# Routing of a mixture of experts: logits from the raw residual, a ratio of two in place of the softmax, index tables from the stage before

### Which function is being tuned?

```python
x = x + _L0_xattn_ref(ctx_1024, ctx_1024, _layernorm(x, axis=-1), mask, ...)
x = x + _L0_attn_ref(_layernorm(x, axis=-1), past_states, ...)
x = x + _L0_ffn_ref(_layernorm(x, axis=-1), gate_w, w1, b1, w2, b2)
return x

def _layernorm(x, axis=-1, eps=1e-05):
    m = jnp.mean(x, axis=axis, keepdims=True)
    v = jnp.var(x, axis=axis, keepdims=True)
    return (x - m) / jnp.sqrt(v + eps)

def _L0_ffn_ref(h, gate_w, w1, b1, w2, b2):       # 14 experts, D 512, F 1024
    x = h.reshape(Bb * Ss, Dd)
    logits = x @ gate_w.T
    probs = jax.nn.softmax(logits, axis=-1)
    top2_p, top2_i = jax.lax.top_k(probs, 2)
    w = top2_p / jnp.maximum(top2_p.sum(-1, keepdims=True), 1e-10)
    hh = jnp.einsum('nd,edf->nef', x, w1) + b1
    hh = jax.nn.gelu(hh, approximate=False)
    all_out = jnp.einsum('nef,efd->ned', hh, w2) + b2
    n = jnp.arange(x.shape[0])
    out0 = all_out[n, top2_i[:, 0]]
    out1 = all_out[n, top2_i[:, 1]]
    moe_out = w[:, 0:1] * out0 + w[:, 1:2] * out1
    return jnp.clip(x + moe_out, -100.0, 100.0).reshape(Bb, Ss, Dd)
```

### What does the change do?

The index tables move to GpSimd's program of the self-attention stage. The logits are products of the transposed raw residual with gate weights from which their mean over the channels is subtracted (the sum comes from a product with ones); the normalisation's factor is applied to the difference of the two best logits, whose exponential gives both shares. The normalised tokens are written after the choice, the shares are computed after the selection matrix of the first job, and their transposition comes after the first gather. The copies of the transposed residual go from VectorE to ScalarE in two halves. Four matmul calls into an unused bank are added at the end of the self-attention's PE program; in the experts' stage the filling calls before the routing go, and those after the logits are two in place of three.

```diff
--- before.py
+++ after.py
@@ -97,10 +97,13 @@
         w2_in = [sem(f"w2_in{b}") for b in range(2)]
         with ExitStack() as mem:
             cross_attention(nc, Buffers(nc, mem), sem, a, ident, ones, xres, wr, past, rk, past_ready)
-        with ExitStack() as mem:
-            self_attention(nc, Buffers(nc, mem), sem, a, ident, ones, xres, wr, past, rk, past_ready, w1_in, w2_in, gw, b1, gate_in)
-        with ExitStack() as mem:
-            experts(nc, Buffers(nc, mem), sem, a, ident, ones, xres, out, wr, past, rk, w1_in, w2_in, gw, b1, gate_in)
+        with ExitStack() as late:
+            tables = Tables(Buffers(nc, late), sem)
+            with ExitStack() as mem:
+                self_attention(nc, Buffers(nc, mem), sem, a, tables, ident, ones, xres, wr, past, rk, past_ready,
+                               w1_in, w2_in, gw, b1, gate_in)
+            with ExitStack() as mem:
+                experts(nc, Buffers(nc, mem), sem, a, tables, ident, ones, xres, out, wr, past, rk, w1_in, w2_in, gw, b1, gate_in)
 
 
 class Buffers:
@@ -112,6 +115,24 @@
 
     def ps(self, name, shape, dt=F32):
         return self.mem.enter_context(self.nc.psum_tensor(name, shape, dt))
+
+
+class Tables:
+
+
+    def __init__(self, mem, sem):
+        self.iota = mem.sb("iota", [P, NE])
+        self.count_to = mem.sb("count_to", [P, P])
+        self.row_no = mem.sb("row_no", [P, 1])
+        self.ready = sem("tables")
+
+    def gpsimd(self, pool):
+        pool.iota(self.iota[:], [[1, NE]], base=0, channel_multiplier=0,
+                  allow_small_or_imprecise_dtypes=True).then_inc(self.ready, 1)
+        pool.iota(self.count_to[:], [[1, P]], base=0, channel_multiplier=0,
+                  allow_small_or_imprecise_dtypes=True).then_inc(self.ready, 1)
+        pool.iota(self.row_no[:], [[0, 1]], base=0, channel_multiplier=1,
+                  allow_small_or_imprecise_dtypes=True).then_inc(self.ready, 1)
 
 
 class Norm:
@@ -129,6 +150,10 @@
         self.ready = sem(f"{name}_ready")
 
     def vector(self, dve, link):
+        self.scales(dve, link)
+        self.apply(dve)
+
+    def scales(self, dve, link):
         for t in range(QT):
             link(dve.bn_stats(self.stats[:, t, :], self.x[:, t, :]))
             link(dve.bn_aggr(self.mv[:, t, :], self.stats[:, t, :]))
@@ -140,6 +165,8 @@
         link(dve.tensor_tensor(self.tmp[:], self.tmp[:], self.ve[:], ALU.mult))
         link(dve.tensor_scalar(self.tmp[:], self.tmp[:], -0.5, 1.5, ALU.mult, ALU.add))
         link(dve.tensor_tensor(self.inv[:], self.inv[:], self.tmp[:], ALU.mult))
+
+    def apply(self, dve):
         for t in range(QT):
             dve.tensor_scalar(self.out[:, t, :], self.x[:, t, :], self.mv[:, t, 0:1], self.inv[:, t:t + 1],
                               ALU.subtract, ALU.mult).then_inc(self.ready, 1)
@@ -709,7 +736,7 @@
                 pe.nop()
 
 
-def self_attention(nc, mem, sem, a, ident, ones, xres, wr, past, rk, past_ready, w1_in, w2_in, gw, b1, gate_in):
+def self_attention(nc, mem, sem, a, tables, ident, ones, xres, wr, past, rk, past_ready, w1_in, w2_in, gw, b1, gate_in):
 
     KT = NP * SP_ // P
     KEYS = SP_ // P
@@ -838,6 +865,7 @@
                 part = slice(CT * state, CT * (state + 1))
                 for n in range(2):
                     pool.partition_all_reduce(most[:, n, part], peak[:, n, part], P, RMAX).then_inc(S["most"], 1)
+            tables.gpsimd(pool)
 
         @block.scalar
         def _(act):
@@ -1290,7 +1318,9 @@
             with pe.Else():
                 pe.nop()
             pe.nop().then_inc(S["left"], 1)
-def experts(nc, mem, sem, a, ident, ones, xres, out, wr, past, rk, w1_in, w2_in, gw, b1, gate_in):
+            for _ in range(4):
+                pe.matmul(bank[:, 3], ones[:], ones[:][:, None, :].to_broadcast([P, CT, P]), start=True, stop=True)
+def experts(nc, mem, sem, a, tables, ident, ones, xres, out, wr, past, rk, w1_in, w2_in, gw, b1, gate_in):
 
     HALF = P // 2
     PAIRS = NE // 2
@@ -1307,7 +1337,7 @@
     h = mem.sb("c_h", [P, QT, D])
     ht = mem.sb("c_ht", [P, CT, SQ])
     b2 = mem.sb("b2", [NE, D])
-    iota = mem.sb("iota", [P, NE])
+    iota, count_to, row_no = tables.iota, tables.count_to, tables.row_no
     prob = mem.sb("prob", [P, QT, NE])
     share = mem.sb("share", [P, QT, NE])
     share_t = mem.sb("share_t", [NE, SQ])
@@ -1316,8 +1346,7 @@
     whichf = mem.sb("whichf", [P, QT, 8])
     pick = mem.sb("pick", [P, QT, 2, NE])
     one = mem.sb("one", [P, QT, 4])
-    count_to = mem.sb("count_to", [P, P])
-    row_no = mem.sb("row_no", [P, 1])
+    gwc = mem.sb("gwc", [P, CT, NE])
     before = mem.sb("before", [P, P])
     chosen = mem.sb("chosen", [P, QT, BLOCKS, NE])
     place = mem.sb("place", [P, QT, NE])
@@ -1347,7 +1376,7 @@
 
     norm = Norm("cnorm", mem, sem, xres, h)
     S = {n: sem("c_" + n) for n in (
-        "b_in", "iota", "dv", "hT", "hE", "logit", "nmax", "p", "share", "chosen", "counted", "over",
+        "b_in", "dv", "hT", "hE", "gw_sum", "gwc", "logit", "apart", "e2", "share", "chosen", "counted", "over",
         "extra", "sel", "gathered", "backed", "mine", "from", "y_out", "scattered", "shT", "shE",
         "up", "raw0", "raw1", "turn", "gelu", "second", "out", "done")}
     w1v = a["w1"].rearrange("e (t p) f -> e p t f", p=P)
@@ -1355,6 +1384,7 @@
     C_PLACE = 64
     C_COUNT = C_PLACE + QT * NE
     C_LIST = C_COUNT + 2
+    C_SUM = D - NE
 
     def wanted(eng, n):
         at = 2 * UNITS + 2 * n
@@ -1403,22 +1433,15 @@
                 sp.dma_start(out[m * P:(m + 1) * P], total[:, m]).then_inc(S["done"], 16)
             sp.wait_ge(S["done"], 32)
 
-        @block.gpsimd
-        def _(pool):
-            pool.iota(iota[:], [[1, NE]], base=0, channel_multiplier=0,
-                      allow_small_or_imprecise_dtypes=True).then_inc(S["iota"], 1)
-            pool.iota(count_to[:], [[1, P]], base=0, channel_multiplier=0,
-                      allow_small_or_imprecise_dtypes=True).then_inc(S["iota"], 1)
-            pool.iota(row_no[:], [[0, 1]], base=0, channel_multiplier=1,
-                      allow_small_or_imprecise_dtypes=True).then_inc(S["iota"], 1)
-
         @block.scalar
         def _(act):
+            for n in range(2):
+                part = slice(2 * n, 2 * n + 2)
+                act.wait_ge(S["hT"], n + 1)
+                act.activation(ht[:, part], ht_ps[:, part], ACT.Copy).then_inc(S["hE"], 1)
             norm.scalar(act)
-            for m in range(QT):
-                act.wait_ge(S["nmax"], 1)
-                act.activation(prob[:, m], small[:, m * NE:(m + 1) * NE], ACT.Exp, bias=one[:, m, 0:1],
-                               accum_out=one[:, m, 1:2]).then_inc(S["p"], 1)
+            act.wait_ge(S["apart"], 1)
+            act.activation(one[:, :, 1], one[:, :, 0], ACT.Exp).then_inc(S["e2"], 1)
             act.activation(junk[:], ones[:, 0:1], ACT.Gelu)
             act.wait_ge(gate_in, 32)
 
@@ -1472,22 +1495,19 @@
         @block.vector
         def _(dve):
             link = Chain(dve, S["dv"])
-            norm.vector(dve, link)
-            dve.wait_ge(S["hT"], 1)
-            dve.tensor_copy(ht[:], ht_ps).then_inc(S["hE"], 1)
-            dve.wait_ge(S["iota"], 3)
+            dve.wait_ge(gate_in, 32)
+            dve.wait_ge(S["gw_sum"], 1)
+            dve.scalar_tensor_tensor(gwc[:], small[:, None, C_SUM:C_SUM + NE].to_broadcast([P, CT, NE]), -1.0 / D, gw[:],
+                                     ALU.mult, ALU.add).then_inc(S["gwc"], 1)
+            norm.scales(dve, link)
+            dve.wait_ge(tables.ready, 3)
             link(dve.tensor_scalar(before[:], count_to[:], row_no[:, 0:1], None, ALU.is_gt))
             dve.wait_ge(S["logit"], 1)
-            dve.tensor_reduce(one[:, :, 0], small[:, 0:QT * NE].rearrange("p (m e) -> p m e", m=QT), AX, ALU.max,
-                              negate=True).then_inc(S["nmax"], 1)
-
             def each(ap):
 
                 return ap.to_broadcast([P, QT, NE])
 
-            dve.wait_ge(S["p"], QT)
-            link(dve.reciprocal(one[:, :, 2], one[:, :, 1]))
-            link(dve.tensor_tensor(prob[:], prob[:], each(one[:, :, 2:3]), ALU.mult))
+            link(dve.tensor_copy(prob[:], small[:, 0:QT * NE].rearrange("p (m e) -> p m e", m=QT)))
             for m in range(QT):
                 link(dve.max(best[:, m], prob[:, m]))
                 link(dve.max_index(which[:, m], best[:, m], prob[:, m]))
@@ -1497,14 +1517,10 @@
                                        each(whichf[:, :, n:n + 1]), ALU.is_equal))
             for n in range(BLOCKS):
                 dve.tensor_tensor(chosen[:, :, n], pick[:, :, 0], pick[:, :, 1], ALU.add).then_inc(S["chosen"], 1)
-            link(dve.tensor_tensor(one[:, :, 3], best[:, :, 0], best[:, :, 1], ALU.add))
-            link(dve.tensor_scalar(one[:, :, 3], one[:, :, 3], 1e-10, None, ALU.max))
-            link(dve.reciprocal(one[:, :, 3], one[:, :, 3]))
-            for n in range(2):
```

(58 more changed lines are left out.)

### Where does the old version spend its time?

How to read it: one execution, slowest core, us unless ns; L and a number is a source line. 1 busy time by engine, 2 the same in 40 slices (tenths; PEclk the granted TensorE clock), 3 DMA queues, 4 the chain that set the end, 5 groups by cost and what they waited for, 6 DMA issues and landing times. The chain is left out here.

```text
span 1422.2 us, 39424 instructions
## 1 busy us (share of the span) xinstructions
PE 1317.2 (93%) x15646; PEld 691.6 (49%) x15646; DVE 1051.3 (74%) x516; ACT 1027.5 (72%) x1468; POOL 23.3 (2%) x21
## 2 busy tenths in 40 slices
PE   4999999999999799999999999989999899799997
PEld 3555555555555455555555555545464554444443
DVE  4999999999999899999999999822524565421111
ACT  3999999999999799999999999601210773222222
POOL 2000000000000000000000000000200000000000
PEclk8999999999999999999999999999999999899999
DMA  7444444444444354444444444140100300999995
GB/s 258 143 150 140 151 151 140 151 151 140 151 150 142 113 153 150 140 152 151 140 151 151 140 151 150 51 172 30 32 0 0 120 2 2 336 344 397 400 395 215
DMA packets 104389, 222.50 MB, mean 156 GB/s; under 512 B 9726, under 2 KB 10238, under 8 KB 104332
## 3 DMA queue, kind: packets, MB, share of 16 engines
q1 hardware_dynamic: 104332, 221.71, 47.0%
HBM read 221.15 MB, written 0.52 MB: 156 GB/s over the span
## 5 line engine op out<-in xcount | busy, mean ns | idle before, releaser
L488 DVE TENSOR_TENSOR rk<-rk,probs 128x4096 f32<-128x4096 f32 x194 | 858.4, 4425 | 19.3 <-ACT probs L358 12.2
L358 ACT ACTIVATE probs<-sc_three,bias 128x1536 f32<-128x1536 f32 x392 | 607.6, 1550 | 0.0
L557 PE MATMUL sc_one<-qt,kt 32*128 32x256 f32 x1568 | 444.4, 402 | 51.7 <-ACT probs L356 45.7
L557 PE MATMUL sc_three<-qt,kt 32*128 32x256 f32 x4704 | 449.9, 402 | 0.0
L586 PE MATMUL acc<-probs,nat 128*32 128x256 f32 x6272 | 421.4, 386 | 6.1 <-DVE raw L505 6.1
L557 PEld LDWEIGHTS sc_one<-qt,kt 32*128 32x128 f32 x1568 | 261.6, 185 | 236.1 <-ACT probs L356 211.1
L356 ACT ACTIVATE probs<-sc_one,bias 128x512 f32<-128x512 f32 x392 | 272.2, 694 | 16.0 <-PE sc_three L557 10.9
L557 PEld LDWEIGHTS sc_three<-qt,kt 32*128 32x128 f32 x4704 | 277.3, 185 | 0.0
L586 PEld LDWEIGHTS acc<-probs,nat 128*32 128x32 f32 x6272 | 164.0, 109 | 205.0 <-issue 131.3
L866 ACT ACTIVATE rk<-b_bank,brk_c 128x512 f32<-128x512 f32 x16 | 11.0, 686 | 114.7 <-PE b_bank L1106 114.7
L367 ACT ACTIVATE x_junk<-msk 128x256 f32<-128x256 int32 x198 | 84.3, 426 | 0.0
(11 more groups left out here) (259 smaller groups left out, 898.3 us busy)
## 6 DMA issues: line engine op xcount, KB each, us to landing
kt<-in_ctx_k SPq DMA_DIRECT2D x196, 256.0 KB, 2.7
nat<-in_ctx_v SPq DMA_DIRECT2D x196, 256.0 KB, 3.1
w<-in_w SPq DMA_DIRECT2D x16, 2048.0 KB, 18.8
msk<-in_mask_c SPq DMA_DIRECT2D x66, 384.0 KB, 3.1
rk<-in_w SPq DMA_DIRECT2D x10, 2048.0 KB, 18.8
wr<-in_w SPq DMA_DIRECT2D x5, 2048.0 KB, 15.8
past<-in_w SPq DMA_DIRECT2D x5, 2048.0 KB, 18.9
past<-in_past_t SPq DMA_DIRECT2D x1, 2048.0 KB, 16.9
```

Of the source, the lines that this page charges most:

```text
L358: act.activation(probs[:, u % SLOTS, 1:HG], three[:, u % 2], ACT.Exp, bias=bias[:, 1, at]).then_inc(S["exp"], 1)
L488: dve.tensor_tensor(into, into, probs[:, u % SLOTS:u % SLOTS + 2], ALU.add).then_inc(S["den"], 1)
L557: return pe.matmul(out, keys[rows], qt[rows, of], start=True, stop=True, tile_position=(HD * j, 0))
```

### How long did it take before?

| | |
|---|---|
| time, median of 3 runs | 1421.17 us (1420.61 to 1421.64) |
| the profiled execution's own time | 1424.09 us |
| its span in the trace | 1422.2 us |
| busy PE / VectorE / ScalarE / GpSimd | 93% / 74% / 72% / 2% |
| granted TensorE clock, mean | 0.984 |
| jobs of the experts (count of line 1542) | 9 |
| start of the experts' stage in the trace | about 1216.5 us |

### Did it help?

About level: a run takes 0.33% less time than it did.

The changed kernel takes 1415.56 us (median of 6 runs, 1414.74 to 1416.05) against 1420.18 us for the kernel before (6 runs); the ratio is 0.9967, 95% interval 0.9955 to 0.9979, so about 4.6 us are gone. Its profiled execution took 1415.42 us, with a span of 1413.5 us.

What follows compares the result with a forecast made beforehand. Weight transfers at about 397 GB/s were taken to set the pace; about 7 us of routing advance would close the roughly 5.0 us hole, the rest being slack: 1421.2 - 4.9 = 1416.3 us, range 1414.2 to 1418.8.

Steps and rivals of the forecast that it cites:

- its one hole: Expert weight stream, slices from 1260.5 us at 112 and 347 GB/s against 397: about 5.0 us lost.
- The advance of the routing: Experts' stage, path to the first second product: about 7 us sooner, mainly without GpSimd's 12.23 us hold.
- The search for the two best: Routing in the experts' stage: started at 1230.8 us before, expected near 1223 us.
- the weights' sum and centring: Start of the experts' stage, remaining on the path to the two best: about 2 us.
- the scales: Start of the experts' stage, remaining on the path to the two best: 3.3 us (1216.5 to 1219.89).
- The 1 us set apart for ScalarE's table load and copies: Experts' stage, ScalarE ahead of the root: table load and copies estimated at 1 us on the path.
- The added matmuls: End of the stage before: four more matmul calls hold its close by perhaps 1 us.
- The way it could have ended no faster: Added matmuls, slower PE clock and weights' sum eat the advance; first second product after 1264.6 us, about 1422 us total.
- slack behind the transfers: Weight stream: of about 7 us advance the hole needs about 5; the rest brings no time.

### Why the prediction held, and where it was off

The main cause of the 4.6 us is the index tables: GpSimd made them at the start of the experts' stage and was held there for 12.23 us, and all routing waited. Moving them alone, with softmax, logits and filling calls as before, gave 1416.46 us against 1420.54, that is 4.1 us (ratio 0.9970); all the rest of the change without that move gave 1419.06 us (ratio 0.9992, interval 0.9983 to 1.0001).

- **The weight stream sets the end, and its one hole is all there is to win.** It was forecast that some 5.0 us could be won, since the stream of expert weights, about 397 GB/s, stood nearly still once while it waited for the first job's second product to free a buffer; the time was to fall by 4.9 us to 1416.3. The hole went, and the last weights landed 4.45 us sooner, counted from the issue of the first pair's last transfers, here called the start of the stream; the time measured is 1415.56 us against 1420.18, a fall of 4.6. That the time itself lies 0.7 us under the forecast, although less was gained, comes from the kernel before, whose median was 1421.17 us over three runs and is 1420.18 over six. The mechanism is shown by putting delay back: with sixteen useless VectorE instructions on the routing path of the changed kernel, which made it 8.0 us longer, the hole opened again and the kernel took 1421.14 us. The Trainium skill, DMA: Bandwidth & Descriptors, section "Measured", lists 341 GB/s for 1 MB and 425 for 16 MB on a single core, for transfers that GpSimd issues. The 397 GB/s of these back-to-back 2 MB transfers, which SyncE issues, lie between the two.
- **The advance of the routing.** About 7 us were forecast, and the first job's second product came 8.2 us sooner: the term was too small by about a microsecond. The search for the two best was put near 1223 us, which is 10.9 us after the stream's start, and it began 11.05 us after it. That the two agree so closely is luck in part, as the 10.9 us leave out that the stage opened 0.9 us later. From the opening to the search it took 5.7 us where 6.5 had been counted: 1.7 for the weights' sum and centring, 3.4 for the scales (the forecast's 3.3 are 3.4 by its own rows too), 0.6 for the triangle and the copy of the logits. The 1 us set apart for ScalarE's table load and copies cost next to nothing: the load ran beside VectorE's statistics, and VectorE waited 0.37 us for the root, in the kernel before 0.27. The timeline after the change has

```profile
1214.96 0.68 DVE L158 BATCH_NORM_STATS2 cnorm_stats<-xres 128x6 f32<-128x512 f32 x1
...
1215.85 1.28 ACT L176 ACT_TABLE_LOAD   x1
...
1217.38 0.17 DVE L163 RECIPROCAL cnorm_inv<-cnorm_std 128x2 f32<-128x2 f32 x1 [0.37 <-ACT cnorm_std L176]
...
1218.37 0.29 DVE L1504 TENSOR_SCALAR before<-count_to,row_no 128x128 f32<-128x128 f32 x1
```

From the search to the end of the first job's second product it took 33.3 us in place of 33.8, a gain that had been left out.
- **The added matmuls.** They were to hold the stage's close by perhaps 1 us; the stage opened 5.37 us after the stream's start in place of 4.46, so 0.9 us. As the advance exceeded the hole all the same, this hardly shows in the time; the calls alone were not measured.
- **The way it could have ended no faster.** A slower TensorE clock and the longer VectorE path were to eat the advance. The granted clock did fall, in a stretch that follows 4.2 us of TensorE work with small products; but it fell before the change as well, so the first gather was about as slow in both (2.7 us after, 3.0 before) and the advance stayed whole. Each row is a stretch with TensorE's, weight loads', VectorE's, ScalarE's and GpSimd's busy time, then the granted clock (0.50 is the lower level, 1.2 GHz; between 0.50 and 1.00 both levels occurred), the transfers' share and GB/s; after the change

```profile
1213.20:1217.40 4.20, 4.12 (x32) 4.01 (x33) 2.06 (x7) 2.72 (x5) 0.00 (x0) 0.87 0.98 343
1217.40:1221.00 3.60, 3.60 (x6) 1.21 (x6) 3.12 (x20) 1.25 (x1) 0.00 (x0) 0.50 1.04 384
1221.00:1228.30 7.30, 6.94 (x33) 5.53 (x32) 4.69 (x22) 2.29 (x4) 0.00 (x0) 0.62 1.05 394
```

and before it, over counts and first gather:

```profile
1232.90:1240.00 7.10, 7.10 (x32) 5.80 (x32) 3.41 (x18) 0.00 (x1) 0.00 (x0) 0.55 1.02 407
```

- **Where it was off: the edge of the hole.** The prediction took all advance beyond the hole for slack behind the transfers, with a sharp edge: 5 us needed, the rest free. Of the 8.2 us of advance some 3.2 would then be free, or 8.2 - 4.45 = 3.8 by the landings of the two traces. With six useless VectorE instructions that lengthened the changed kernel's path by just 3.8 us it took 1416.96 us against 1415.56, 1.4 us more (1.0 by the ratios), and a slice of the stream fell to 275 GB/s. Only some 2.4 to 2.8 us were free, so the hole needed 5.4 to 5.8 us of advance. In that run the request for the next weights went out 48.1 us after the stream's start, 0.8 us before the rate fell, and the rate was full again only 7.8 us after the request. In the changed kernel the request goes out at 44.4 us and leaves no dip. So here a request 0.8 us ahead came too late and one some 4.5 us ahead (an estimate, with the rate taken to fall at the same 48.9 us) came in time; where between the two the edge lies is not shown.

What all the rest of the change, with the raw logits and the ratio of two, is worth without the move stays within the runs' uncertainty (1.1 us by the ratio, interval from 2.4 us gained to 0.1 us lost). With the move it adds 0.9 us by the medians of two comparisons whose intervals overlap. The new arithmetic and the four added matmul calls were not tried by themselves.

### What carries over to other kernels?

When transfers set the end of a stage, look for holes in their rate and for the event that ends each hole; shortening the path to that event pays at most the size of the hole. Here the largest wait on the path brought 4.1 us, and all that was removed besides added 0.9 by the medians, which the intervals don't tell from nothing. Constants of a late stage can be made by an idle engine a stage sooner. Slack behind a stream should not be counted up to the moment at which its queue runs dry: here a request 0.8 us ahead of that moment was already too late.

### What did the hardware show that was not expected?

GpSimd's hold at the start of the stage came to 12.23 us in the kernel before and 10.38 us with the tables put back into the changed one, and it vanished where GpSimd had no work in that stage (its drain there took 46 ns). It was let go 16.7 us after the start of the weight stream in the first case and 15.7 us after it in the second, where the stage opened 0.9 us later, both times while the stream ran at full rate. Whether the hold hangs on the transfers, for one by way of GpSimd's code, was not tried and stays open. The Trainium skill, Runtime: NRT & Kernel Launch, section "Instruction fetch mechanics", says that engines fetch their instructions in blocks over a DMA queue of their own, and that a jump outside the blocks at hand stalls until the fetch is done; the hold would fit that, and no run here shows it. What the trace does show speaks rather against it: the queues that the profile lists for instructions moved no packet from 1212 to 1233 us in the kernel before, and the hold lasted from 1216.65 to 1228.88 us; nor did they from 1209 to 1229 us in the second case. Whether GpSimd's fetches would show in these queues is not known.

The restart of the stream is gradual. In the kernel before, after a full stop, the rate climbed from 79 to 391 GB/s over some 3 us; the transfers between 1240 and 1271 us (GB/s in 40 slices of 0.775 us), with the next request at 1264.64 us:

```profile
GB/s 410 386 383 388 388 383 386 375 378 391 388 386 386 388 391 412 402 423 412 396 412 407 407 418 418 402 407 381 132 42 0 0 0 79 243 359 299 391 410 354
```

With six instructions of delay, request at 1258.60 us, the same view has no stop, only a stretch from 1259.4 to 1266.4 us between 201 and 367; against 397 it is worth about 2.0 us, and the last weights landed 1.4 us later:

```profile
GB/s 391 383 383 386 396 386 391 381 383 386 388 394 404 407 394 412 412 412 418 407 396 418 402 412 423 367 264 248 201 256 293 330 280 304 402 410 396 420 391 399
```
